# Statistics of the second half between the steps of the first normalisation, and the second block's stack in two halves

## The chip, the cores and the metric

The kernel runs on the eight cores of one Trainium2 chip, without a collective between them. A core has the engines TensorE (PE in the rows, its weight loads PEld), VectorE (DVE), ScalarE (ACT), GpSimd (POOL) and SyncE (SP, which here only starts transfers). Each engine takes its own instructions in the order in which they are written; between engines there are semaphores. The metric is the device time of the slowest core in microseconds (us).

## The reference

The input x is 1 x 256 x 96 x 96 in float32: 256 channels of 9216 pixels. Two layers follow each other.

```python
def _gn(v, G=32, eps=1e-5):                     # normalise 8 channels x 9216 pixels at a time
    g = v.reshape(B_, G, C_ // G, H_, W_)
    return ((g - mean(g)) / sqrt(var(g) + eps)).reshape(v.shape)

x = x + _L0_conv_ref(_gn(x), Wq, bq, Wk, bk, Wv, bv)
x = x + _L1_conv_ref(_gn(x), Wc, bc, Woff, boff, Wwt, bwt)

# layer 0: the absolute values are quantised to 255 levels per channel (least and greatest value),
#          a low band of their 2-D spectrum is kept (high_pass mask), the magnitude FQ goes on
fuse_Query = conv1x1(FQ, Wq, bq); Fuse_Q_mask = max over rows of fuse_Query.reshape(H, C*W)
fuse_Value = conv1x1(fuse, Wv, bv)
return fuse_Value + fuse_Value * mask           # the softmax over an axis of length 1 gives ones
# layer 1: per pixel 4 heads sample the projected image bilinearly at offsets that come from x
```

## The kernel before

The program has two blocks with a barrier between them; this is the part that the change touches.

**First block, load and statistics.** The channels are two halves of 128 (index t = 0, 1), the pixels 18 chunks of 512. SP starts the transfers of x in pieces (`PIECES`: six of three chunks for t = 0; five of three chunks, one of two and one of one for t = 1), with the matrix `group`, the weights `wv` and a bias between the halves. DVE takes `bn_stats` of every chunk as its piece lands (`chunk_stats(t)`, line 379). `normalise(t)` is a generator with three parts. Its first part merges the 18 results (`bn_aggr`, L388). Its second waits for the group means from PE (`mean_out`) and makes the group variance (L393 to L396). Its third waits for ScalarE's square root (`std_out`) and makes the reciprocal (L399), the shift (L401, which signals `norm_ready`) and the scaled weights in a high and a low part (L404, L405, which signals `wv_ready`). In the kernel before all three parts for t = 0 run before the first `bn_stats` of t = 1.

**PE** has idle products on a mask of zeros (`idle_turns`, L640), which compute nothing that is used, around the two products of each normalisation (`group_sums`, L611 and L615). Before everything it waits for `group` (`c_landed`). Then come the products of v: `v_half(n, 0)` for six units as soon as `wv_ready` is 1, and `v_half(n, 1)` when it is 2.

**GpSimd** makes the low parts of x: for t = 0 in six pieces (L521, 128x1536), of which the fifth waits for `norm_ready`, for t = 1 in 18 chunks (L534, 128x512), the first of which waits until every piece of t = 1 has landed. From the third chunk on each waits for the products of an earlier one (`v_psum`). The first L534 also releases SP's next loads (`ring_ready`; `ana`, 1736 KB, is the first of them).

**Extremes and levels.** ScalarE writes |x normalised| to a ring of four buffers, DVE reads each twice: `greatest` (L413) and `least` (L418), nine times for each half, then `scales` makes the quantisation. The first pair, `greatest(0, 0)` and `least(0, 0)`, stands between the parts of the second normalisation. Then levels are rounded (L443), turned on PE (L681) and multiplied with a basis (L689).

**Second block, its start.** DVE copies the coefficients out of PSUM (`coef_ready`). PE sums them with two products of 256 columns each into one PSUM bank (L1415, `summed`). DVE makes the stack from it in two halves, cb = 0 and 1 (L981, L982, `stack_ready`). `parts(n)` (L1350) are the synthesis products of chunk n; ScalarE squares them (L1216, L1217), DVE adds (L991), ScalarE takes the root (L1223); `queries(n, h)` (L1371) multiplies the root with Wq on top of a bias that `bias_rows` (L1336) puts in the bank, for n = 0 within `queries`. `busy` (L1333) are products that nobody uses. After that come 18 chunks in which PE is busy nearly throughout.

The order of the work is written out by hand; no scheduler moves anything. The part of DVE's order that the change moves:

```python
for _ in chunk_stats(0): pass
for _ in normalise(0): pass
for _ in chunk_stats(1): pass
second_norm = normalise(1)
next(second_norm); greatest(0, 0); next(second_norm); least(0, 0); next(second_norm)
```

Of the kernel before, what the change touches and what calls it, by code (L numbers as in the profile page):

```python
# [27 lines left out]
P = 128  # L28
# [118 lines left out]
def build(nc, x, WqT, bq, WvT, bv, WpT, bp, own_grid, own_first, out):  # L147
# [8 lines left out]
    with ExitStack() as ctx:  # L156
# [47 lines left out]
        with ExitStack() as c0:  # L204
# [29 lines left out]
            with ExitStack() as c1:  # L234
# [103 lines left out]
                with nc.Block(no_gpsimd_drain=True) as block:  # L338
# [26 lines left out]
                    def _(dve):  # L365
# [88 lines left out]
                        for _ in chunk_stats(0):  # L454
                            pass
                        for _ in normalise(0):
                            pass
                        for _ in chunk_stats(1):
                            pass
                        second_norm = normalise(1)  # L460
                        next(second_norm)
                        greatest(0, 0)
                        next(second_norm)
                        least(0, 0)
                        next(second_norm)
                        dve.wait_ge(norm_ready, CB)
# [18 lines left out]
                    def _(pool):  # L485
# [30 lines left out]
                        for i, n in enumerate(PIECES[0]):  # L516
                            here = slice(FIRST_OF[0][i] * CHUNK, (FIRST_OF[0][i] + n) * CHUNK)
                            pool.wait_ge(high_ready, i + 1)
                            if i == len(PIECES[0]) - 2:
                                pool.wait_ge(norm_ready, 1)  # L520
                            G.tensor_tensor(x_parts[:, 1, here], xs[:, 0, here], x_parts[:, 0, here].bitcast(F32),  # L521
                                            ALU.subtract).then_inc(low_ready, 1)


                        for i in range(len(PIECES[1])):
                            pool.wait_ge(x_landed[1][i], 16)
                        for c in range(NCH):
                            if c < HIGHS:
                                pool.wait_ge(first_high_ready, c + 1)
                            else:  # L530
                                pool.wait_ge(high_landed[c % HIGHS], 16 * (c // HIGHS))
# [72 lines left out]
                    def _(pe):  # L604
                        T = nc.tensor
                        pe.wait_ge(c_landed, 16)

# [35 lines left out]
                        pe.wait_ge(stats_done, NCH - 4)  # L643
                        idle_turns(8)
                        group_sums(0)
                        idle_turns(9)
# [60 lines left out]
            with ExitStack() as c3:  # L707
# [179 lines left out]
                with nc.Block(no_gpsimd_drain=True) as block:  # L887
# [84 lines left out]
                    def _(dve):  # L972
                        V = nc.vector
                        V.tensor_copy(coef[:, :], ps[0:STACK, 6, 0:CB * P]).then_inc(coef_ready, 1)

                        dve.wait_ge(summed, 1)
                        both = ps[0:STACK, 4, :].rearrange("p (a n) -> p a n", a=2)
                        r = slice(2 * ROWS, STACK)
                        for cb in range(CB):
                            here = slice(cb * P, (cb + 1) * P)  # L980
                            link(dve, V.tensor_copy(stack[:, :, here], both[:, :, here]))  # L981
                            V.tensor_tensor(stack[r, :, here], both[r, :, here], stack[r, :, here].bitcast(F32), ALU.subtract) \  # L982
                                .then_inc(stack_ready, 1)
# [341 lines left out]
                    def _(pe):  # L1325
# [28 lines left out]
                        def queries(n, h):  # L1354
# [9 lines left out]
                            else:  # L1364
                                if n >= 1:
                                    pe.wait_ge(max_done, 2 * n)
                                bias_rows(4 + h)
                            for i in range(2 * h, 2 * h + 2):
# [44 lines left out]
                        pe.wait_ge(coef_ready, 1)  # L1413
                        for i in range(2):
                            m = T.matmul(ps[0:STACK, 4, i * C:(i + 1) * C], sel[:, i, :], coef[:, :], start=True, stop=True)  # L1415
                        m.then_inc(summed, 1)
                        busy(7, 4)
                        parts(0)
                        busy(7, 5)
                        for n in range(NCH):  # L1420
# [182 lines left out]
```

## Time and profile before

| | |
|---|---|
| runs, us | 321.82, 321.98, 323.74; median 321.98 |
| the profiled execution: time, us | 323.49 |
| its span (first to last instruction, slowest core, core 1), us | 321.7 |
| spans of the eight cores, us | 315.1 to 321.7 |
| busy: PE, DVE, ACT, POOL | 82%, 81%, 61%, 47% of the span |
| first block ends, second begins, us from the span's start | 119.3 |

The profile is one execution on the chip, read on its slowest core. Times in rows are us from the start of the span. "Idle before" is the time in which the engine did nothing just ahead of an instruction, with what ended it behind an arrow. In a row of several instructions (x18) the duration is that of all of them; the durations of single instructions overlap by some hundredths, so the pitch (the time from start to start) is a little less than the duration.

### The profile page before, as it was taken

How to read it: one execution, taken by the hardware profiler on the slowest of the kernel's cores; microseconds unless marked ns; L12 is line 12 of the kernel's file. 1: busy time of each engine (PE TensorE's matmuls, PEld its weight loads, DVE VectorE, ACT ScalarE, POOL GpSimd, SP SyncE). 2: the span in 40 equal slices, each digit the busy share in tenths (PEclk: the TensorE clock that was granted, in tenths of full speed). 3: DMA queues.
4: the chain of work that ended last, by engine and by line, in shares of the span. 5: the costliest groups of instructions: out<-in, count | busy, mean ns of one | idle time of the engine just before them, and what ended most of it. 6: DMA issues, size and time to landing. Idle time of an engine off the chain costs nothing.

```text
span 321.7 us, 4210 instructions; the slowest of 8 cores (315.1 to 321.7 us)
## 1 busy us (share of the span) xinstructions
PE 264.5 (82%) x1322; PEld 199.7 (62%) x1322; DVE 259.7 (81%) x509; ACT 194.7 (61%) x336; POOL 149.8 (47%) x144
## 2 busy tenths in 40 slices
PE   0036598999968989999999999999779869786696
PEld 0013456888857864878888888887436746554475
DVE  1676989999978965577989989998985569998593
ACT  2555217898888936888898989985234174215010
POOL 6985607676620001204554636456433746865310
PEclk9999959999997999999999999999995567959599
DMA  6999374433310105220588676766894999999971
GB/s 153 304 297 331 130 260 98 92 86 92 94 24 2 24 4 123 64 51 24 155 226 238 207 217 205 225 215 226 296 301 128 261 297 335 304 334 309 309 265 49
DMA packets 34531, 59.19 MB, mean 184 GB/s; under 512 B 3307, under 2 KB 24590, under 8 KB 34382
## 3 DMA queue, kind: packets, MB, share of 16 engines
q1 hardware_dynamic: 25294, 32.84, 31.7%
q0 software_dynamic: 9216, 26.09, 29.1%
q8 instruction: 11, 0.18, 0.2%
q14 instruction: 10, 0.08, 0.1%
HBM read 38.66 MB, written 20.25 MB: 183 GB/s over the span
## 4 chain that ended last, share of the span: by engine, by line
PE 33%; DMA 14%; DVE 7%; POOL 4%; issue 3%; ACT 1%; DVEq 0%; POOLq 0%; ACTq 0%
PE ps L1371 19%; DMA xs<-table,index 7%; DMA v<-table,index 7%; PE ps L1350 5%; PE ps L1406 4%; POOL v L967 3%; DVE stats L1034 2%; PE ps L1392 1%; DVE v L1027 1%; DVE wq L1162 1%; PE ps L1336 1%; PE ps L1380 1%; PE ps L1538 1%; DVE xs L1062 0%; DVE small L1069 0%
## 5 line engine op out<-in xcount | busy, mean ns | idle before, releaser
L1371 PE MATMUL ps<-wq,s_ring 128*128 128x256 f32 x288 | 67.8, 380 | 0.1
L952 POOL TENSOR_TENSOR xs<-xs,v 128x512 f32<-128x512 f32 x34 | 43.8, 1307 | 46.2 <-DVE v L1027 46.0
L1371 PEld LDWEIGHTS ps<-wq,s_ring 128*128 128x128 f32 x288 | 54.0, 191 | 7.5 <-issue 0.9
L569 ACT ACTIVATE a_ring<-xs,small 128x1024 f32<-128x1024 f32 x36 | 42.9, 1236 | 3.1 <-PE ps L681 1.8
L640 PE MATMUL ps<-pick_mask 128*128 128x512 bf16 x37 | 13.9, 535 | 24.4 <-DMA group<-const_group 21.2
L991 DVE TENSOR_TENSOR s_ring<-sq_ring,ps 128x512 f32<-128x512 f32 x36 | 24.2, 683 | 7.9 <-ACT ps L1217 6.8
L379 DVE BATCH_NORM_STATS2 stats<-xs 128x6 f32<-128x512 f32 x36 | 22.0, 676 | 10.0 <-DMA xs<-in_x_dram 10.0
L967 POOL DMA_INDIRECT v<-table,index x18 | 19.3, 1073 | 19.3 <-DVE index L1107 9.2
L576 ACT ACTIVATE v<-ps,small 128x512 f32<-128x512 f32 x36 | 22.8, 684 | 7.7 <-PE ps L633 7.7
L999 DVE TENSOR_REDUCE row_max<-ps 128x16 f32<-128x512 f32 x36 | 24.6, 683 | 3.3 <-PE ps L1371 3.3
L232 POOL DMA_DIRECT2D syn_ring<-const_syn x18 | 9.6, 535 | 34.2 <-PE ps L1350 18.0
L1216 ACT ACTIVATE sq_ring<-ps 128x512 f32<-128x512 f32 x36 | 21.5, 597 | 6.6 <-PE ps L1350 6.5
L1246 ACT COPY stage<-ps 128x512 f32<-128x512 f32 x36 | 20.3, 578 | 8.6 <-PE ps L1406 8.6
L1027 DVE SCALAR_TENSOR_TENSOR v<-ps,v 128x1024 f32<-128x1024 f32 x18 | 22.0, 1222 | 4.2 <-PE ps L1392 4.2
L967 POOL DMA_INDIRECT xs<-table,index x18 | 18.7, 1039 | 13.0 <-DMA xs<-table,index 10.9
L1223 ACT ACTIVATE s_ring<-s_ring 128x512 f32<-128x512 f32 x36 | 22.6, 630 | 2.4 <-DVE s_ring L991 2.4
L1350 PE MATMUL ps<-syn_ring,stack 96*128 96x512 f32 x72 | 23.3, 442 | 0.6 <-DVE s_ring L991 0.2
L521 POOL TENSOR_TENSOR x_parts<-xs,x_parts 128x1536 fp32r<-128x1536 f32 x6 | 20.7, 3480 | 5.6 <-DVE small L401 5.1
L640 PEld LDWEIGHTS ps<-pick_mask 128*128 128x128 bf16 x37 | 4.6, 138 | 29.9 <-DMA group<-const_group 21.2
L1162 DVE SCALAR_TENSOR_TENSOR wq<-xs,weights,wq 128x256 f32<-128x256 f32 x44 | 18.8, 480 | 5.0 <-DMA xs<-table,index 4.7
L413 DVE TENSOR_REDUCE mxs<-a_ring 128x1 f32<-128x1024 f32 x18 | 21.8, 1210 | 0.2
L418 DVE TENSOR_REDUCE mns<-a_ring 128x1 f32<-128x1024 f32 x18 | 21.8, 1209 | 0.0
(190 smaller groups left out, 607.2 us busy)
## 6 DMA issues: line engine op xcount, KB each, us to landing
table<-stage SPq DMA_DIRECT2D x72, 256.0 KB, 3.1
xs<-in_x_dram SPq DMA_DIRECT2D x11, 768.0 KB, 15.9
syn_ring<-const_syn POOLq DMA_DIRECT2D x18, 192.0 KB, 4.5
syn_ring<-in_x_dram POOLq DMA_DIRECT2D x8, 256.0 KB, 3.1
ana<-const_ana SPq DMA_DIRECT2D x1, 1736.0 KB, 8.0
high_ring<-in_x_dram POOLq DMA_DIRECT2D x6, 256.0 KB, 3.0
out_dram<-own SPq DMA_DIRECT2D x4, 256.0 KB
xs<-in_x_dram SPq DMA_DIRECT2D x1, 512.0 KB, 19.5
```

The source lines that it names most:

```text
L379: V.bn_stats(stats[:, t, j, :], xs[:, t, j * CHUNK:(j + 1) * CHUNK]).then_inc(stats_done, 1)
L569: S.activation(a_ring[i % RING][:, :], xs[:, t, j * QCH:(j + 1) * QCH], ACT.Abs, scale=column(scale)[:, t:t + 1], bias=column(bias)[:, t:t ...
L576: S.activation(v[:, ob, c * CHUNK:(c + 1) * CHUNK], ps[:, v_bank(CB * c + ob), :], ACT.Identity, bias=column("bvp")[:, ob:ob + 1]).then_in ...
L952: nc.gpsimd.tensor_tensor(xs[:, cb, here], xs[:, cb, here], v[:, cb, here], ALU.add) \
L967: nc.gpsimd.indirect_dma_start(places[a], None, table, bass.IndirectOffsetOnAxis(ap=index[:, t, k:k + 1], axis=0)) \
L991: V.tensor_tensor(s2_ring[n % 2][cb][:, :], sq_ring[cb][:, :], ps[:, 2 * cb + 1, :], ALU.add).then_inc(s2_ready, 1)
L999: V.tensor_reduce(row_max[n // 3 % 2][:, n % 3, 2 * h:2 * h + 2, :], ps[:, 4 + h, :].rearrange("p (t g r) -> p t r g", t=2, r=BLOCKS), AX_ ...
L1027: V.scalar_tensor_tensor(v[:, :, columns(n)], both, 1.0, v[:, :, columns(n)], ALU.add, ALU.mult).then_inc(y_ready, 1)
L1162: V.scalar_tensor_tensor(part_sum[n % 2], corner, weight, part_sum[n % 2], ALU.mult, ALU.add).then_inc(added, 1)
L1223: S.activation(s2_ring[n % 2][cb][:, :], s2_ring[n % 2][cb][:, :], ACT.Sqrt).then_inc(root_ready, 1)
L1350: m = T.matmul(ps[:, 2 * cb + i, :], stack[:, i, cb * P:(cb + 1) * P], syn_ring[n % 2][0:STACK, :], start=True, stop=True)
L1371: m = T.matmul(o, s2_ring[n % 2][kb][:, i * P:(i + 1) * P], wq[:, kb, :], start=False, stop=kb == CB - 1, skip_group_check=True)
```

## The change

- DVE: the second part of `normalise(0)` runs after the first `bn_stats` of t = 1, the third after the third of them; the other 15 follow. In the second normalisation `greatest(0, 0)` moves behind the second part and `least(0, 0)` behind the third.
- GpSimd: the fifth piece of L521 waits for `wv_ready` in place of `norm_ready`; each L534 waits for its own piece of x in place of all of them.
- PE, first block: the wait for `group` moves behind the first eight idle turns.
- Second block: the sums are made and signalled by halves, into two banks; DVE waits for each half; the bias rows of the first chunk move from `queries(0, h)` to the place behind `parts(0)`; `busy` has 2 and 3 in place of 4 and 5 products.

The diff, without its unchanged parts:

```diff
-                        for _ in normalise(0):
-                            pass
-                        for _ in chunk_stats(1):
-                            pass
+                        first_norm = normalise(0)
+                        next(first_norm)
+                        for j, _ in enumerate(chunk_stats(1)):
+                            if j in (0, 2):
+                                next(first_norm)
                         second_norm = normalise(1)
+                        next(second_norm)
                         next(second_norm)
                         greatest(0, 0)
                         next(second_norm)
                         least(0, 0)
-                        next(second_norm)
...
                             if i == len(PIECES[0]) - 2:
-                                pool.wait_ge(norm_ready, 1)
+                                pool.wait_ge(wv_ready, 1)
...
-                        for i in range(len(PIECES[1])):
-                            pool.wait_ge(x_landed[1][i], 16)
                         for c in range(NCH):
+                            if c in FIRST_OF[1]:
+                                pool.wait_ge(x_landed[1][FIRST_OF[1].index(c)], 16)
...
-                        pe.wait_ge(c_landed, 16)
...
                         idle_turns(8)
+                        pe.wait_ge(c_landed, 16)
                         group_sums(0)
...
-                        dve.wait_ge(summed, 1)
-                        both = ps[0:STACK, 4, :].rearrange("p (a n) -> p a n", a=2)
                         r = slice(2 * ROWS, STACK)
                         for cb in range(CB):
                             here = slice(cb * P, (cb + 1) * P)
-                            link(dve, V.tensor_copy(stack[:, :, here], both[:, :, here]))
+                            dve.wait_ge(summed, cb + 1)
+                            both = ps[0:STACK, 4 + cb, 0:2 * P].rearrange("p (a n) -> p a n", a=2)
+                            link(dve, V.tensor_copy(stack[:, :, here], both))
...
                                 if n >= 1:
                                     pe.wait_ge(max_done, 2 * n)
-                                bias_rows(4 + h)
+                                    bias_rows(4 + h)
...
-                        for i in range(2):
-                            m = T.matmul(ps[0:STACK, 4, i * C:(i + 1) * C], sel[:, i, :], coef[:, :], start=True, stop=True)
-                        m.then_inc(summed, 1)
-                        busy(7, 4)
+                        for cb in range(CB):
+                            for i in range(2):
+                                m = T.matmul(ps[0:STACK, 4 + cb, i * P:(i + 1) * P], sel[:, i, :],
+                                             coef[:, cb * P:(cb + 1) * P], start=True, stop=True)
+                            m.then_inc(summed, 1)
+                        busy(7, 2)
                         parts(0)
-                        busy(7, 5)
+                        for h in range(2):
+                            bias_rows(4 + h)
+                        busy(7, 3)
```

VectorE, behind the aggregate of the first half (L388); `small` holds the per-channel columns, `stats` the chunk statistics:

```order
+L379 BN_STATS stats<-xs 128x6
 L393 TENSOR_TENSOR small<-small,ps 128x1
 L394 TENSOR_TENSOR small<-small 128x1
 L395 COPY small<-ps 128x1
 L396 TENSOR_TENSOR small<-small 128x1
+L379 BN_STATS stats<-xs 128x6 x2
 L399 RECIPROCAL small<-small 128x1
 L401 SCALAR_TENSOR_TENSOR small<-small 128x1
 L404 TENSOR_SCALAR wv_high<-wv,small 128x256
 L405 SCALAR_TENSOR_TENSOR wv_low<-wv,small,wv_high 128x256
-L379 BN_STATS stats<-xs 128x6 x18
+L379 BN_STATS stats<-xs 128x6 x15
```

Three of the eighteen statistics of the second half now stand inside the first normalisation, one ahead of its second part and two ahead of its third.

VectorE, the second normalisation from the end of its second part (L396); L413 is `greatest(0, 0)`, which stood ahead of L393, L418 is `least(0, 0)`, and L468 or L469 adds the bias of v:

```order
 L396 TENSOR_TENSOR small<-small 128x1
-L418 TENSOR_REDUCE mns<-a_ring 128x1
+L413 TENSOR_REDUCE mxs<-a_ring 128x1
 L399 RECIPROCAL small<-small 128x1
 L401 SCALAR_TENSOR_TENSOR small<-small 128x1
 L404 TENSOR_SCALAR wv_high<-wv,small 128x256
 L405 SCALAR_TENSOR_TENSOR wv_low<-wv,small,wv_high 128x256
-L468 TENSOR_TENSOR small<-small,ps 128x2
+L418 TENSOR_REDUCE mns<-a_ring 128x1
+L469 TENSOR_TENSOR small<-small,ps 128x2
```

Between L396 and L399 there is still one reduction, and the other now stands behind the scaled weights, ahead of the addition.

TensorE at the start of the second block, before (L1336 bias rows, L1333 `busy`, L1415 the sums, L1350 `parts`, L1371 `queries`):

```order
L1336 MATMUL ps<-bqs,ones 128x512
L1333 MATMUL ps<-ones 128x512 x2
L1415 MATMUL ps<-coef,late_first 96x256 x2
L1333 MATMUL ps<-ones 128x512 x4
L1350 MATMUL ps<-syn_ring,stack 128x512 x4
L1333 MATMUL ps<-ones 128x512 x5
L1350 MATMUL ps<-syn_ring,stack 128x512 x4
L1336 MATMUL ps<-bqs,ones 128x512
L1371 MATMUL ps<-wq,s_ring 128x256 x4
L1336 MATMUL ps<-bqs,ones 128x512
L1371 MATMUL ps<-wq,s_ring 128x256 x4
```

and in the changed kernel (the same lines are L1337, L1334, L1417, L1351 and L1372 there):

```order
L1337 MATMUL ps<-bqs,ones 128x512
L1334 MATMUL ps<-ones 128x512 x2
L1417 MATMUL ps<-coef,late_first 96x128 x4
L1334 MATMUL ps<-ones 128x512 x2
L1351 MATMUL ps<-syn_ring,stack 128x512 x4
L1337 MATMUL ps<-bqs,ones 128x512 x2
L1334 MATMUL ps<-ones 128x512 x3
L1351 MATMUL ps<-syn_ring,stack 128x512 x4
L1372 MATMUL ps<-wq,s_ring 128x256 x8
```

The two sums have become four of half the width, and the two bias rows that stood in front of each half of the first queries now stand ahead of the second chunk's parts.

## Rows read from the trace of the kernel before

**Rows 1.** The page's first line.
```profile
span 321.7 us, 4210 instructions; the slowest of 8 cores (315.1 to 321.7 us)
```

**Rows 2.** Timeline, VectorE: start, us, engine, line, operation, count, [idle before <-releaser].
```profile
22.82 0.64 DVE L388 BATCH_NORM_AGGREGATE small<-stats 128x2 f32<-128x108 f32 x1
25.08 0.15 DVE L393 TENSOR_TENSOR small<-small,ps 128x1 f32<-128x1 f32 x1 [1.62 <-PE ps L611]
...
27.25 0.16 DVE L399 RECIPROCAL small<-small 128x1 f32<-128x1 f32 x1 [1.56 <-ACT small L551]
...
27.91 3.58 DVE L405 SCALAR_TENSOR_TENSOR wv_low<-wv,small,wv_high 128x256 fp32r<-128x256 f32 x1
31.41 10.77 DVE L379 BATCH_NORM_STATS2 stats<-xs 128x6 f32<-128x512 f32 x18
42.21 0.64 DVE L388 BATCH_NORM_AGGREGATE small<-stats 128x2 f32<-128x108 f32 x1
...
45.77 0.17 DVE L399 RECIPROCAL small<-small 128x1 f32<-128x1 f32 x1
...
46.43 0.49 DVE L405 SCALAR_TENSOR_TENSOR wv_low<-wv,small,wv_high 128x256 fp32r<-128x256 f32 x1
47.89 0.16 DVE L468 TENSOR_TENSOR small<-small,ps 128x2 f32<-128x2 f32 x1 [0.97 <-PE ps L658]
47.96 1.21 DVE L413 TENSOR_REDUCE mxs<-a_ring 128x1 f32<-128x1024 f32 x1
...
91.37 0.75 DVE L443 TENSOR_SCALAR a_ring<-a_ring,small 128x1024 f32<-128x1024 f32 x1
```

**Rows 3.** One line's instructions: two of x's transfers, t = 1, pieces 0, 4.
```profile
L347 SPq DMA_DIRECT2D xs<-in_x_dram x1: 622/622/622, 8.0 to 8.0; - x1
DMA to landing us min/median/max: 17.5/17.5/17.5
...
L347 SPq DMA_DIRECT2D xs<-in_x_dram x1: 1922/1922/1922, 15.1 to 15.1; - x1
DMA to landing us min/median/max: 20.2/20.2/20.2
```

**Rows 4.** Timeline, GpSimd.
```profile
27.76 7.11 POOL L521 TENSOR_TENSOR x_parts<-xs,x_parts 128x1536 fp32r<-128x1536 f32 x2 [5.14 <-DVE small L401]
37.42 2.49 POOL L534 TENSOR_TENSOR low_ring<-xs,syn_ring 128x512 fp32r<-128x512 f32 x2 [2.55 <-DMA xs<-in_x_dram]
```

**Rows 5.** Timeline, TensorE.
```profile
39.27 3.04 PE L640 MATMUL ps<-pick_mask 128*128 128x512 bf16 x9 [3.25 <-DVE stats L379]
...
47.64 0.48 PE L631 MATMUL ps<-syn_ring,wv_high 128*128 128x512 f32 x1
...
49.12 0.39 PE L631 MATMUL ps<-syn_ring,wv_high 128*128 128x512 f32 x1
...
91.92 0.39 PE L633 MATMUL ps<-syn_ring,wv_low 128*128 128x512 f32 x1
```

**Rows 6.** Timeline, TensorE of core 7.
```profile
47.55 0.63 PE L633 MATMUL ps<-syn_ring,wv_low 128*128 128x512 f32 x1
```

**Rows 7.** Windows: stretch, us, busy us of each engine, granted clock, DMA, GB/s.
```profile
42.90:47.60 4.70, 4.69 (x19) 3.03 (x19) 3.86 (x10) 1.50 (x2) 0.00 (x0) 0.55 0.87 325
```

**Rows 8.** Chain that ended last, in order of time: start, us, what.
```profile
120.14 0.88 PE ps L1415 x4
...
126.48 0.38 PE ps L1336
...
128.59 0.22 PE ps L1336
...
152.77 0.87 PE ps L1406 x8
```

**Rows 9.** Timeline, ScalarE, the second root of the first chunk.
```profile
125.71 0.63 ACT L1223 ACTIVATE s_ring<-s_ring 128x512 f32<-128x512 f32 x1 [0.21 <-DVE s_ring L991]
```

**Rows 10.** The page's transfers: engine, operation, KB, median us from issue to landing.
```profile
ana<-const_ana SPq DMA_DIRECT2D x1, 1736.0 KB, 8.0
```

More of the change, by code:

```diff
@@ L980, in _ @@
                             here = slice(cb * P, (cb + 1) * P)
-                            link(dve, V.tensor_copy(stack[:, :, here], both[:, :, here]))
-                            V.tensor_tensor(stack[r, :, here], both[r, :, here], stack[r, :, here].bitcast(F32), ALU.subtract) \
+                            dve.wait_ge(summed, cb + 1)
+                            both = ps[0:STACK, 4 + cb, 0:2 * P].rearrange("p (a n) -> p a n", a=2)
+                            link(dve, V.tensor_copy(stack[:, :, here], both))
+                            V.tensor_tensor(stack[r, :, here], both[r, :, :], stack[r, :, here].bitcast(F32), ALU.subtract) \
                                 .then_inc(stack_ready, 1)
```

## The prediction

> **What bounds the kernel now.** I read the page first: PE and DVE are each busy for some four fifths of a 321.7 us span [rows 1], so no engine is the bound everywhere and each stage has to be read for itself. The chain that ended last came second. It reaches back only to the barrier at 119.3 us and consists of PE's work through the 18 chunks, later of the gathers. So whatever brings the first chunk's queries forward moves all that follows. For the first block I read the engines' timelines instead, and there DVE is the line that has no gaps: the first aggregate at 22.82, the second at 42.21, the extremes from 47.96, and then reductions back to back until the levels begin at 91.37 [rows 2]. PE's products of v run beside them and end with the one that starts at 91.92 [rows 5], half a microsecond from DVE's start of the levels. So the two are level, and a gain has to reach both. What the reader should look for is how DVE spends the time from 23.46 (end of the first aggregate) to 42.21.
>
> **First normalisation.** Now it takes from 23.46 to 31.41. DVE is idle for 1.62 (PE's group mean) and 1.56 (the square root), and L405, the low part of the weights, takes 3.58 us. The same instruction takes 0.49 in the second normalisation [rows 2]. What differs is GpSimd: the signal of L401 starts its fifth L521 at 27.76, and L405 ends about when that one does, half of 7.11 us later [rows 4]. Then 18 statistics follow in 10.77, 0.60 each. The second of the two L521 lies beside the first third of them, so I take 0.60 beside GpSimd's work too.
>
> In the changed kernel, on core 1:
> - The statistic of chunk 0 stands ahead of the group mean, and its piece, issued at 8.0, lands 17.5 later, at 25.5 [rows 3]. So DVE, free at 23.46, waits 2.0 us there. This is later than the 25.08 at which it takes the mean now: the first part of the reordering is a loss of about one microsecond. With the chunk, 26.1.
> - The four operations of the second part take 0.61 (from 25.08 to 1.56 ahead of 27.25): 26.7.
> - The root comes 1.56 later, at 28.3. Two statistics (1.2) fit within that.
> - L399 to the start of L405 takes 0.66, L405 now 0.49, since GpSimd waits for it: 29.4, in place of 31.41.
> - Nine statistics (chunks 3 to 11) would end at 34.8. Piece 4, issued at 15.1, lands at 35.3 [rows 3], and six statistics follow: the second aggregate starts at 38.9. The last piece has landed by 37.4, when it releases GpSimd [rows 4]. One statistic behind it is 38.0, so it doesn't decide.
>
> The gain is 42.21 - 38.9 = **3.3 us**. Bounds: without the wait for piece 4 it is 3.8. If that piece lands a microsecond later, it is 2.3. PE's wait for `group` behind the idle turns costs nothing and could give one microsecond to the group mean, but DVE waits for x there in any case, so I count nothing.
>
> **GpSimd.** Its two L521 start at 29.4 in place of 27.76, so they end at 36.5. The two L534 (2.49) follow at once and end at 39.0, against 39.91 now [rows 4]. PE wants them with the first product of the second half, at 47.64 now [rows 5] and 44.3 then. With 5 us of cover the waits by pieces are worth nothing, and the later L521 costs nothing. Without that cover it would be the 1.6 us of the later start.
>
> **Second normalisation.** From its aggregate to `greatest(0, 1)` it takes 5.75 now (42.21 to 47.96). `greatest` still lies ahead of the root and in its shadow. `least` (about 1.2) leaves that shadow and goes behind L405, where DVE now waits 0.97 for PE [rows 2]. The net is a loss of **0.2 us**. If the group mean came as late as the first one (1.62), `greatest` would end 0.4 behind the root, so the bound is 0.6. For DVE that leaves 3.1 us. PE's products hang on the root and on L401, so they come 3.3 earlier.
>
> **Second block.** The sums take 0.88 [rows 8]. With half of them done first, DVE can start up to 0.44 earlier. If a product of 128 columns took as long as one of 256, it would be nothing. The nearest row of 128 columns, the turns of L1406, has 0.11 apiece where the four records of the sums have 0.22 for 256, so the time goes with the columns and I take 0.4. DVE needs the second half only after its first two operations, so it waits no more. The bias rows stand twice on the path, at 0.38 and 0.22 [rows 8]. The second root ends at 126.34 [rows 9], ahead of the 126.48 at which the first of them starts, so the root doesn't take its place as the limit. Counted at the 0.22 that back-to-back products take, the two give 0.44, at most 0.60. Moved, they fill the place of `busy` products and cost nothing. Together **0.8 us**, between 0.4 and 1.0.
>
> **Sum.** 3.3 - 0.2 + 0.8 = 3.9 us: the span goes from 321.7 to 317.8. The profiled execution took 323.49, 1.5 above the median of the runs, with a span of 321.7. I take the difference off the median, 321.98: **318.1 us**.
>
> **Rivals.**
> 1. *PE's clock is at its lower level when the products of v start.* Between its last product of the first half and the idle turns PE stood idle for 3.25 us [rows 5], and in the window up to 47.60 the granted clock was 0.55, near the lower of its levels (1.2 of 2.4 GHz), although PE was busy throughout [rows 7]. On core 1 it was back for the products of v: one takes 0.39 [rows 5]. On core 7 it was not: 0.63 [rows 6]. The change keeps that idle stretch and moves the products 3.3 us up, so they may meet the slow stretch. A stretch of 4.7 us at the lower level holds seven or eight of 0.63, each 0.24 late: 1.8 us for PE. DVE isn't slowed, but PE and DVE are level at the end of the stage, so nearly all of it counts: 319.9. For it: core 7. Against it: on core 1 the clock came back while PE did the same idle turns, which move up as well. The Trainium skill, "TensorE: Matmul & The Clock Gate", section "HAM oscillation — how this bites in real kernels", says that idle gaps throttle PE again at each return. By it the clock falls here as now, which the window agrees with.
> 2. *The landings, or another core, decide.* The slowest core is the one that counts, and x lands at its own time on each. If piece 4 lands a microsecond later and the second normalisation loses its 0.6, the first block gives 1.7 and the sum is 2.5: 319.5. The other way, a core 1 with earlier landings gives 3.8, and the upper bounds of the second block 1.0: 317.4 or a little less.
> 3. *Slower: the early `ana` load holds up x.* The first L534 releases it, and now starts by 36.5 in place of 37.42, on cores with early landings sooner. It moves 1736 KB, 8.0 us to landing [rows 10]. If it took bandwidth from another core's last pieces, the statistics there would stand still. Held for the whole 8.0, the second aggregate would start at 46.9, 4.7 later than now, and the time would be 321.98 + 4.7 + 0.2 - 0.8 = 326.1. It decides from a delay of 4 us on, half a load. Against it: on core 1 the L534 ends after x has landed.
> 4. *GpSimd's later work meets the second normalisation.* Its L534 end at 39.0, and DVE's next operation of two inputs follows the aggregate, which ends at 39.5. With half a microsecond of overlap more, DVE waits for at most one L534 (1.2 us): 319.3. The Trainium skill, "GPSIMD Engine Reference", section "1. Specifications", names DVE instructions with two SBUF inputs as those that contend with GpSimd. By it L405 is slow now for the reason above, and the trace agrees (3.58 against 0.49).
>
> **Chances.** The forecast 0.62 (317.0 to 319.0), the clock 0.13, landings or overlap with a smaller gain (319.0 to 320.5) 0.15, a gain above 5 us 0.05, slower or no change 0.05. The range is 316.8 to 320.4. It leaves out the largest gains, the worst of the small ones and the slow case, some 0.15. A measurement of this kernel can tell about 1%, 3.2 us, from no change. Faster by more than that is below 318.8, which nearly all of the forecast and the large gains are: 0.62. Within 1%: 0.34. Slower: 0.04.
>
> **What would show it.** Right: L405 of the first half at 0.5 us; an idle stretch of about 2 us ahead of the first statistic of t = 1; the second aggregate at 38.9 (core 1); `greatest(0, 1)` at 44.9, the levels at 88.3; the second block's first queries 0.8 closer to its start; and from there to the end the same length as now. Wrong: L405 still above 3 us; a second aggregate that waits for x beyond 40; products of v at 0.63 for long; PE's last v product later than DVE's levels by more than now; or the 18 chunks growing by what the start gave.

## The result, and the profile after

The changed kernel took 318.8 us (median of 4 runs, 317.83 to 333.75) beside 322.1 for the kernel before on the same chip: a ratio of 0.9871, 95% interval 0.9837 to 0.9904. The profiled execution took 317.83. On the three other chips of the experiments some cores stood at a granted clock near 0.86 and took some 15 us longer, in 50 of 52 runs with any part of the changed first block and in 20 of 48 runs without, for a reason that stays open, so whole programs were slower there with the change (on the first of them 334.2 by medians, and 323.0 before), and for the experiments I give stages, and mean spans over the other cores ("undisturbed"; 318.2 for the kernel before on each chip). The gain in program time is thus shown by the first pair alone. Such mean spans can be almost a microsecond off: from the first query product to the end the changed kernel took 193.4 in its first profile and 192.7 on the four undisturbed cores of its second. So small differences are taken from stages.

The page's first line of the changed kernel (before: [rows 1]):

```profile
span 316.0 us, 4208 instructions; the slowest of 8 cores (311.1 to 316.0 us)
```

The slowest core is now core 3. Its VectorE timeline (before: [rows 2]; columns as there):

```profile
21.84 0.64 DVE L388 BATCH_NORM_AGGREGATE small<-stats 128x2 f32<-128x108 f32 x1
23.69 0.69 DVE L379 BATCH_NORM_STATS2 stats<-xs 128x6 f32<-128x512 f32 x1 [1.21 <-DMA xs<-in_x_dram]
24.30 0.14 DVE L393 TENSOR_TENSOR small<-small,ps 128x1 f32<-128x1 f32 x1
...
26.65 0.48 DVE L405 SCALAR_TENSOR_TENSOR wv_low<-wv,small,wv_high 128x256 fp32r<-128x256 f32 x1
27.05 5.65 DVE L379 BATCH_NORM_STATS2 stats<-xs 128x6 f32<-128x512 f32 x9
33.02 3.65 DVE L379 BATCH_NORM_STATS2 stats<-xs 128x6 f32<-128x512 f32 x6 [0.32 <-DMA xs<-in_x_dram]
36.71 0.64 DVE L388 BATCH_NORM_AGGREGATE small<-stats 128x2 f32<-128x108 f32 x1
...
40.67 1.22 DVE L418 TENSOR_REDUCE mns<-a_ring 128x1 f32<-128x1024 f32 x1
42.00 0.16 DVE L469 TENSOR_TENSOR small<-small,ps 128x2 f32<-128x2 f32 x1
42.07 1.21 DVE L413 TENSOR_REDUCE mxs<-a_ring 128x1 f32<-128x1024 f32 x1
...
86.76 0.75 DVE L443 TENSOR_SCALAR a_ring<-a_ring,small 128x1024 f32<-128x1024 f32 x1
```

L405 has fallen from 3.58 to 0.48. The idle stretches of the first normalisation are down to a wait for piece 0 (1.21). `least` (L418) now stands right ahead of L469, which starts 0.11 behind its end (41.89), where 0.97 of waiting stood; on the six cores with full clock in this stretch it does not wait at all. GpSimd's timeline shows the price of the short L405, a fifth L522 that starts only behind L405 (before: [rows 4]):

```profile
27.28 6.94 POOL L522 TENSOR_TENSOR x_parts<-xs,x_parts 128x1536 fp32r<-128x1536 f32 x2 [4.94 <-DVE wv_low L405]
34.15 2.53 POOL L535 TENSOR_TENSOR low_ring<-xs,syn_ring 128x512 fp32r<-128x512 f32 x2
```

TensorE's timeline (before: [rows 5]) and two windows of the same core (columns as in [rows 7]):

```profile
33.77 2.12 PE L640 MATMUL ps<-pick_mask 128*128 128x512 bf16 x9 [2.12 <-DVE stats L379]
37.40 0.38 PE L611 MATMUL ps<-small,group 128*128 128x1 f32 x2 [1.52 <-DVE small L388]
...
42.32 0.63 PE L632 MATMUL ps<-low_ring,wv_high 128*128 128x512 f32 x1
...
46.12 0.39 PE L632 MATMUL ps<-low_ring,wv_high 128*128 128x512 f32 x1
```

```profile
36.00:41.70 5.70, 4.28 (x19) 2.65 (x20) 4.98 (x13) 0.26 (x1) 0.68 (x1) 0.78 0.90 319
41.70:46.00 4.30, 4.30 (x11) 3.43 (x12) 4.19 (x6) 2.48 (x4) 0.99 (x2) 0.50 0.23 63
```

After standing idle for 2.12 and 1.52 us TensorE starts its products of v at a granted clock of 0.50, 1.2 of 2.4 GHz. They take 0.63 each until 46.1. This holds on cores 1 and 3; on the six others they take 0.39 from the start.

The chain at the start of the second block (before: [rows 8]):

```profile
115.52 0.45 PE ps L1417 x4
...
117.02 0.73 PE ps L1351 x2
...
120.70 0.74 PE ps L1351 x2
121.45 0.67 PE ps L1372 x2
```

The four sums pass in 0.45 instead of 0.88 (L1417 was L1415), and neither half has a bias row (L1337, before L1336) ahead of its queries.

Stages, as means over the eight cores of the two profiled executions, in us:

| stage | before | after | difference | forecast |
|---|---|---|---|---|
| start to landing of piece 4 | 33.93 | 33.60 | -0.32 | 0 |
| to the second aggregate | 7.33 | 3.72 | -3.61 | -3.3 |
| to `greatest(0, 1)` | 5.41 | 5.22 | -0.19 | +0.2 |
| to the levels | 43.53 | 44.15 | **+0.62** | 0 |
| to the copy of the scales | 27.95 | 27.84 | -0.11 | 0 |
| to the first query product | 7.37 | 6.73 | -0.64 | with the next: -0.8 |
| to the end | 193.82 | 193.43 | -0.39 | 0 |
| span, mean of cores | 319.34 | 314.69 | -4.64 | -3.9 |

The line in bold is the one that nobody ordered. On every core one operation of 128x1 in `scales(0)` has grown from 0.16 to 1.46 to 1.78 us, on cores 1 and 3 a second one in `scales(1)` stayed at 1.16, and on the six others that one is gone; before, each core had one of 1.15 to 1.29 in `scales(1)`, and core 7 alone one of 0.94 in `scales(0)`. In the kernel before, `scales(0)` falls into a gap of GpSimd (core 1; VectorE, then GpSimd):

```profile
67.17 0.16 DVE L432 TENSOR_TENSOR small<-small 128x1 f32<-128x1 f32 x1
```

```profile
65.41 1.31 POOL L534 TENSOR_TENSOR low_ring<-xs,syn_ring 128x512 fp32r<-128x512 f32 x1
67.61 0.57 POOL L512 DMA_DIRECT2D high_ring<-in_x_dram  x1 [0.88 <-PE ps L633]
```

In the changed kernel it does not. VectorE and GpSimd of core 0 there, in one timeline each:

```profile
61.45 0.16 DVE L429 TENSOR_TENSOR small<-small 128x1 f32<-128x1 f32 x1
...
62.03 1.78 DVE L432 TENSOR_TENSOR small<-small 128x1 f32<-128x1 f32 x1
```

```profile
61.88 0.57 POOL L513 DMA_DIRECT2D high_ring<-in_x_dram  x1 [0.88 <-PE ps L633]
62.47 1.30 POOL L535 TENSOR_TENSOR low_ring<-xs,syn_ring 128x512 fp32r<-128x512 f32 x1
```

L432 begins while GpSimd issues a transfer and ends (63.81) with the L535 behind that (63.77).

### The profile page after: what moved, and what is told of

Same layout as the page of the kernel before. It is cut to its first block, busy times and chain, and to the rows that moved or that the text cites. A ratio compares the mean times of both kernels' runs of the same rounds, so it can differ in the third digit from the quotient of the medians.

```text
span 316.0 us, 4208 instructions; the slowest of 8 cores (311.1 to 316.0 us)
## 1 busy us (share of the span) xinstructions
PE 262.7 (83%) x1322; PEld 196.6 (62%) x1322; DVE 258.4 (82%) x509; ACT 194.7 (62%) x336; POOL 148.8 (47%) x144
## 4 chain that ended last, share of the span: by engine, by line
PE 33%; DMA 20%; DVE 3%; POOL 2%; issue 2%; ACT 1%; SPq 1%; POOLq 0%; DVEq 0%; ACTq 0%
PE ps L1372 19%; DMA v<-table,index 10%; DMA xs<-table,index 10%; PE ps L1351 5%; PE ps L1407 4%; POOL xs L953 1%; DMA table<-stage 1%; PE ps L1393 1%; POOL v L968 1%; DVE v L1028 1%; PE ps L1381 1%; PE ps L1543 1%; PE ps L1337 1%; SPq L909 0%; SPq L907 0%
## 5 line engine op out<-in xcount | busy, mean ns | idle before, releaser
L1372 PE MATMUL ps<-wq,s_ring 128*128 128x256 f32 x288 | 67.7, 380 | 0.1
L953 POOL TENSOR_TENSOR xs<-xs,v 128x512 f32<-128x512 f32 x34 | 43.8, 1306 | 46.3 <-DVE v L1028 46.1
L1372 PEld LDWEIGHTS ps<-wq,s_ring 128*128 128x128 f32 x288 | 53.9, 191 | 7.8 <-issue 1.4
L640 PE MATMUL ps<-pick_mask 128*128 128x512 bf16 x37 | 10.9, 439 | 21.1 <-DVE stats L379 21.1
L1493 PE MATMUL ps<-v,stage 128*128 128x256 f32 x48 | 17.8, 506 | 8.3 <-DMA v<-table,index 4.9
L1351 PE MATMUL ps<-syn_ring,stack 96*128 96x512 f32 x72 | 23.4, 442 | 0.6 <-DVE s_ring L992 0.2
L522 POOL TENSOR_TENSOR x_parts<-xs,x_parts 128x1536 fp32r<-128x1536 f32 x6 | 20.6, 3452 | 5.1 <-DVE wv_low L405 4.9
L413 DVE TENSOR_REDUCE mxs<-a_ring 128x1 f32<-128x1024 f32 x18 | 21.8, 1210 | 0.1
L418 DVE TENSOR_REDUCE mns<-a_ring 128x1 f32<-128x1024 f32 x18 | 21.8, 1209 | 0.0
L1407 PE MATMUL ps<-ident,xs 128*128 128x128 f32 x144 | 19.3, 276 | 2.7 <-POOL xs L953 2.5
```

The lines of the kernel that those rows point to most:

```text
L953: nc.gpsimd.tensor_tensor(xs[:, cb, here], xs[:, cb, here], v[:, cb, here], ALU.add) \
L1351: m = T.matmul(ps[:, 2 * cb + i, :], stack[:, i, cb * P:(cb + 1) * P], syn_ring[n % 2][0:STACK, :], start=True, stop=True)
L1372: m = T.matmul(o, s2_ring[n % 2][kb][:, i * P:(i + 1) * P], wq[:, kb, :], start=False, stop=kb == CB - 1, skip_group_check=True)
L1407: m = T.transpose(ps[:, 6 + h, a * C + cb * P:a * C + (cb + 1) * P], xs[:, cb, at:at + P], ident[:, :])
```

## The experiments

**1. The wait alone.** The kernel before, with one line of the change.

```diff
-                                pool.wait_ge(norm_ready, 1)
+                                pool.wait_ge(wv_ready, 1)
```

> The kernel before with one edit: the fifth piece of L521 waits for wv_ready. Theory 1 (the stall of L405 was the loss, and x's landing is the floor whichever way the statistics stand): L405 at 0.49, the 18 statistics start 3.1 us earlier and wait for x instead, the second aggregate starts 2.5 to 4 us earlier than in the kernel before on the same kind of landings (4.3 to 5.3 us behind the landing of piece 4 becomes 3.7), and the time falls by 2.5 to 3.3 us: 318.8 to 319.6. Theory 2 (the statistics between the steps carry the gain, by filling the 1.62 and 1.56 us of waiting): at most half of that, 320.5 or more.

VectorE, then GpSimd, of core 1:

```profile
26.32 0.48 DVE L405 SCALAR_TENSOR_TENSOR wv_low<-wv,small,wv_high 128x256 fp32r<-128x256 f32 x1
26.72 10.77 DVE L379 BATCH_NORM_STATS2 stats<-xs 128x6 f32<-128x512 f32 x18
37.52 0.64 DVE L388 BATCH_NORM_AGGREGATE small<-stats 128x2 f32<-128x108 f32 x1
```

```profile
26.95 6.93 POOL L521 TENSOR_TENSOR x_parts<-xs,x_parts 128x1536 fp32r<-128x1536 f32 x2 [4.32 <-DVE wv_low L405]
```

L405 takes 0.48 on all cores, and the second aggregate follows piece 4 by 4.43 in the mean, 2.9 less than before. That is most of the 3.6, as theory 1 had it. Its floor, x's landing, is reached on core 7 alone: on the seven others the 18 statistics run without a gap, and 3.72 becomes 3.86 to 5.25. 18 undisturbed spans of its other runs have a mean of 314.4, against 318.2 before and 314.4 of the changed kernel beside them. Why the line alone does as well there as the whole change stays open. A long operation in `scales(0)` does not part the two, since this profile has one of 1.47 to 1.49 on every core (where TensorE's products of v take 0.43).

**2. All but the wait.** The same line the other way, in the changed kernel.

> The changed kernel with the fifth piece of L521 waiting for norm_ready again. Theory 1: L405 is held again for some 3 us (3.4 to 3.6), the 15 remaining statistics run without a wait for x and end 1.5 to 2 us later than in the changed kernel, so the second aggregate starts about 40.5, and the time is 319.5 to 320.5, half of the gain lost. Theory 2: the time stays within 0.5 us of the changed kernel, since the three statistics that were moved cover the stall.

VectorE, then GpSimd, of core 3:

```profile
27.43 3.59 DVE L405 SCALAR_TENSOR_TENSOR wv_low<-wv,small,wv_high 128x256 fp32r<-128x256 f32 x1
...
39.96 0.64 DVE L388 BATCH_NORM_AGGREGATE small<-stats 128x2 f32<-128x108 f32 x1
```

```profile
27.28 7.12 POOL L522 TENSOR_TENSOR x_parts<-xs,x_parts 128x1536 fp32r<-128x1536 f32 x2 [4.94 <-DVE small L401]
```

L405 is back at 3.59. It begins 0.15 behind the first of the two L522 (3.46) and ends 0.28 behind it. The aggregate follows piece 4 by 6.25 (mean of six cores), so the new order of statistics gives 1.1 us without the wait, and 0.7 (4.43 to 3.72) with it. The mean span is 316.8 (40 cores), so 1.4 of the 3.8 are left, which is theory 1 again.

**3. The second block alone.** The kernel before, with the halves, the moved bias rows and the shorter `busy`; and, as a second kernel, with the halves only:

```diff
-                            m = T.matmul(ps[0:STACK, 4, i * C:(i + 1) * C], sel[:, i, :], coef[:, :], start=True, stop=True)
+                                m = T.matmul(ps[0:STACK, 4 + cb, i * P:(i + 1) * P], sel[:, i, :],
+                                             coef[:, cb * P:(cb + 1) * P], start=True, stop=True)
```

> The kernel before with the whole part of the change in the second block (sums of the scales by halves, bias rows of the first n moved behind the turn). First theory (the prediction's terms, as the changed kernel's trace has them): from the copy of the scales to the first query product 7.37 becomes 6.73 us, another 0.22 goes between the first and the second half of the queries' first blocks, the first and second normalisation stay as before (second aggregate near 42.2, from its extremes to the levels 43.4), so the time is 0.8 us under the kernel before. Rival: the 0.8 is not all seen at the end since the last stage waits for something else; then the turn-to-end stretch grows by what the start gains.

> The kernel before with the sums by halves alone, the bias rows and the busy products of TensorE left where they were. If the halves and the moved bias rows are worth what the prediction gave each (0.4 and 0.44), the copy of the scales is 6.97 us ahead of the first query product, against 7.37 before and 6.73 with both. If the halves carry all of it, 6.73; if the bias rows carry all of it, 7.37.

With both, the first query product comes 6.73 behind the copy of the scales on all eight cores; with the halves, 6.94 to 6.96. So the halves are worth 0.42 and the first bias row 0.22: in the chain of the second kernel (core 5) that row is still there, ahead of the first query product at 124.64.

```profile
123.67 0.73 PE ps L1350 x2
124.41 0.02 issue
124.43 0.38 PE ps L1336
```

The second row lies behind that product, between the two halves of the first queries. From the first query product to the next chunk's parts (L1350) the second kernel takes 3.48 on every core and the first 3.34, so this row is worth 0.14 and not another 0.22. That is 0.42 + 0.22 + 0.14 = 0.78, of which 0.64 lies ahead of the first query. The mean span of the first kernel, 317.3 (28 cores), is 0.9 under 318.2, but that of the second, 318.8 (14 cores), is above it, so spans do not resolve gains of this size. The first kernel's `scales(0)` has no long operation; the second's has one on core 6 alone (1.25), where the products of v take 0.63 at first.

**4. Scales without pairs.** In the changed kernel the four two-input operations of `scales` get their second input as a pointer scalar, as this one:

```diff
-                            link(dve, V.tensor_tensor(lrstd, rstd, sc, ALU.mult))
+                            link(dve, V.tensor_scalar(lrstd, rstd, sc, None, ALU.mult))
```

> The changed kernel with the four one-column operations of scales (ptp, lrstd, lnmr, low) written with the second column as a per-channel scalar operand and not as a second tensor; the values are the same. If the second tensor input is what waits for GpSimd's L535, no operation of scales takes over 0.3 us, and greatest(0, 1) to the first rounded levels takes 42.4 us on every core (43.9 to 44.7 in the changed kernel). If any DVE operation beside L535 waits, the long ones stay. For the time: if DVE decides when the levels start, it falls by 1 to 2 us against the changed kernel; if PE's products of v are level with it, as the prediction had it, the first turn waits for them and it falls by 0.3 to 1.0 us.

VectorE, then GpSimd, of core 7:

```profile
60.12 0.21 DVE L432 TENSOR_SCALAR small<-small 128x1 f32<-128x1 f32 x1
60.37 0.21 DVE L433 TENSOR_SCALAR small<-small 128x1 f32<-128x1 f32 x1
```

```profile
59.91 0.58 POOL L513 DMA_DIRECT2D high_ring<-in_x_dram  x1 [0.89 <-PE ps L633]
60.51 1.30 POOL L535 TENSOR_TENSOR low_ring<-xs,syn_ring 128x512 fp32r<-128x512 f32 x1
```

They begin inside GpSimd's issue, as L434 (60.62) does inside its L535, and take 0.21 as everywhere. From `greatest(0, 1)` to the levels it takes 42.84 on every core, where 43.9 to 44.8 stood. I expected 42.4: each operation now costs 0.05 more, which is 0.4 over both scales. But on cores whose products of v began at the lower clock (2, 3 and 4) the gain stops at TensorE. Core 2, VectorE and TensorE:

```profile
86.54 0.75 DVE L443 TENSOR_SCALAR a_ring<-a_ring,small 128x1024 f32<-128x1024 f32 x1
89.18 0.75 DVE L443 TENSOR_SCALAR a_ring<-a_ring,small 128x1024 f32<-128x1024 f32 x1 [1.89 <-ACT a_ring L570]
```

```profile
89.11 0.40 PE L633 MATMUL ps<-syn_ring,wv_low 128*128 128x512 f32 x1
89.35 1.26 PE L682 MATMUL ps<-identh,a_ring 128*128 128x128 f16 x16
```

The turn (L682) comes 2.81 behind the levels instead of 0.86: TensorE still has products of v to do. The mean span is 313.9 (32 cores) against 314.4 for the changed kernel.

**5. The same edit in the kernel before**, to separate the form from the collision.

> The kernel before with the scales' four operations in the form with a pointer scalar, nothing else. Its trace has one long operation on each core, of 1.15 to 1.31 us. If a two-input operation waits out GpSimd's and one with a pointer scalar does not, the extremes to the levels go from 43.4 to 42.84 us on every core and the time falls by 0.6 us; if the new form is what is faster whatever GpSimd does, the gain is the same as in the changed kernel, 1.1 us.

From `greatest(0, 1)` to the levels: 43.4 before, 42.85 here on every core, the 0.6 of the one long operation that there was. So the form alone is not faster; what it saves is the collision. The turn then follows the levels by 1.33 to 1.51 instead of 0.86 on seven cores, and up to the copy of the scales 71.48 becomes 70.74. The mean span is 317.7 (78 cores), 0.4 under 318.2; the ratio over the whole runs, 0.9984 (0.9939 to 1.003), is no difference that can be measured.

**6. Longer turns.** The changed kernel with 12 more empty turns of TensorE behind the early products of v, and 14 in place of 9 ahead of the group sums.

```diff
                             v_half(n, 0)
+                        idle_turns(12)
...
-                        idle_turns(9)
+                        idle_turns(14)
```

> The changed kernel with 12 empty turns of TensorE behind the products of v that start early, and 14 in place of 9 ahead of the second group sums, so that TensorE does not stand still while it waits for the second normalisation. If the slower clock of the products of v on cores 1 and 3 costs what rival 1 said, the eighteen products of the second v half pass at 0.39 us each on all cores, the second aggregate is 5.17 us ahead of its extremes on all cores and both cores lose one of their two long operations in the scales (44.7 becomes 43.9 us from extremes to levels): slowest span 0.8 us shorter. If the turns stand in the way of the sums instead, the second aggregate to extremes grows by up to 0.6 us on all cores.

TensorE of core 3:

```profile
31.87 7.01 PE L640 MATMUL ps<-pick_mask 128*128 128x512 bf16 x26
38.71 0.31 PE L611 MATMUL ps<-small,group 128*128 128x1 f32 x2
```

The turns stand in the way: the group sums come 1.2 behind the start of their aggregate (37.48), where 0.7 stood, and from that aggregate to `greatest(0, 1)` the eight cores take 5.61 to 9.05. Too many turns, then; whether they hold the clock, this profile does not show. The mean span is 315.5 (12 cores).

**7. Last pieces of one.** The changed kernel with finer transfers at the end of x.

```diff
-                PIECES = [[3] * 6, [3] * 5 + [2, 1]]
+                PIECES = [[3] * 6, [3] * 4 + [2, 1, 1, 1, 1]]
```

> The changed kernel with the second half of x in pieces of 3, 3, 3, 3, 2, 1, 1, 1, 1 channels blocks in place of 3, 3, 3, 3, 3, 2, 1. The last statistic of the second half waits for the last landing and then has one piece left: in the changed kernel six statistics of 0.61 us pass behind the last wait. If the landing of the pieces sets the second aggregate, pieces of one let the statistics follow closer and the aggregate comes up to 1 us earlier; if VectorE is already behind the landings (27.05 to 32.7 in one run without a gap but 0.3 us), it moves by 0.3 us at most, and two more transfers may land later by up to 0.5 us.

VectorE of core 2:

```profile
27.65 8.99 DVE L379 BATCH_NORM_STATS2 stats<-xs 128x6 f32<-128x512 f32 x15
36.68 0.64 DVE L388 BATCH_NORM_AGGREGATE small<-stats 128x2 f32<-128x108 f32 x1
```

The 15 statistics behind L405 run without a gap, on six of the eight cores. So VectorE's own work is the limit there, and what it waits for pieces behind L405 in the changed kernel, 0 to 0.62 on its eight cores, is all that finer pieces could give. The second aggregate starts at 36.9 in the mean of the four undisturbed cores, the changed kernel's at 36.9 and 37.3 in two profiles, so no gain is shown; the mean span is 314.2 (14 cores).

**8. The changed kernel twice more.**

> The changed kernel once more, beside the three that follow, with two questions. First: in its first profile the stage from greatest(0, 1) to the first rounded levels (L443) took 43.9 to 44.7 us on the eight cores, against 43.4 in most of the kernel before, because one of the one-column operations with two inputs in scales(0) took 1.5 to 1.8 us beside GpSimd's L535. If that is a matter of where DVE and GpSimd now stand to each other, it comes again: 43.9 or more on at least six cores. If it was chance in that one execution, most cores show 43.4. Second: the time, 317.8 to 319 against 322.

> The changed kernel once more: 43.9 to 44.0 us from the extremes to the levels on cores with one long operation in the scales, 44.7 on those with two, where the products of v began at half clock; L405 0.48 us; the time about 3.5 us under the kernel before.

The first (four undisturbed cores) has 44.0 to 44.8 from `greatest(0, 1)` to the levels, one long operation on two cores and two on the two whose products of v began at half clock, L405 at 0.48 and 6.74 to the queries, as in the first profile. Of the second, eight undisturbed spans have 314.7 in the mean.

**9. Both repairs.** The scales without pairs, beside a smaller dose of turns (5 behind the early products, 11 ahead of the sums); and the scales alone again.

> The changed kernel with both: the scales' four 128x1 operations take one input from SBUF and the other as a pointer scalar, and TensorE has 5 empty turns behind the early products of v and 11 in place of 9 ahead of the second group sums. With the scales alone changed, the extremes to the levels took 42.84 us on every core, but on three cores the products of v began at half clock (first nine and a half of them 3.97 us instead of 2.17) and the queries' turn came 2.8 to 3.2 us behind the levels instead of 0.86. If a TensorE that stands still ahead of the sums is what lowers its clock, and the turns fill that without standing in the sums' way, the first products take 2.17 us on all undisturbed cores, the turn follows the levels by 0.86 on all, and the cores' mean is 0.5 us under that of the scales alone; if the turns stand in the way, the second aggregate to extremes is 5.5 us or more in place of 5.17.

> The same kernel as scales_without_pairs, once more beside the others: 42.84 us from the extremes to the levels on every core, no long operation in the scales, and 0.86 us from the levels to the turn except on cores whose products of v began at half clock (2.8 to 3.2). On undisturbed cores about 0.5 us under the changed kernel in the mean.

TensorE of core 1, and a window of it:

```profile
34.60 3.63 PE L640 MATMUL ps<-pick_mask 128*128 128x512 bf16 x16
38.45 0.38 PE L611 MATMUL ps<-small,group 128*128 128x1 f32 x2 [0.22 <-DVE small L388]
...
42.30 0.39 PE L632 MATMUL ps<-low_ring,wv_high 128*128 128x512 f32 x1
```

```profile
42.00:46.00 4.00, 3.00 (x14) 2.14 (x13) 4.00 (x5) 2.97 (x4) 2.02 (x3) 1.00 0.97 329
```

The sums wait for VectorE, not for the turns, and the granted clock is 1.00 where the changed kernel's core 3 had 0.50. All six undisturbed cores start their products of v at full clock, have no long operation and a turn 0.85 to 0.91 behind the levels. From `greatest(0, 1)` to the copy of the scales they take 70.25, against 71.99 in the changed kernel and 71.48 before. One core of the six (core 0) needed 5.79 to `greatest(0, 1)`, so the dose is about the largest that fits. The mean span is 312.5 (30 cores, 314.8 the longest), under 313.6 (18 cores) with the scales alone, 314.7 (8) changed and 318.2 before, all on the same chip. Of the undisturbed cores with the scales alone (10 in two profiles that show this stretch so), four had begun at half clock; 0 of 6 after 4 of 10 fits the idle stretch as a cause, without settling it: in the changed kernel core 7 idled for 2.20 and 1.52 us around its nine turns and kept the full clock. The gain of this kernel for a whole program is not shown: its runs took 332.0 to 335.8.

## Why the prediction was right, and where it wasn't

- **L405 and GpSimd's wait: right, and shown.** Forecast 0.49, measured 0.48; the line alone brings it there, and without the line it is 3.59.
- **The second aggregate: right in mechanism, somewhat small.** Forecast 3.64 behind the landing of piece 4 (38.9 less 35.26), measured 3.72 on every core. The gain on the stage before is 3.61 rather than 3.3, as the mean of before was 7.33 where core 1 had 6.95. The absolute 38.9 became 36.71 since piece 4 landed 2.3 us earlier on the core that was slowest this time. The wait ahead of the first statistic is 1.2 there instead of 2.0, also by landing.
- **Second normalisation: the term was mis-sized.** Forecast a loss of 0.2, measured a gain of 0.19. The loss that was counted is there: `least`, some 1.2, now stands where VectorE waited 0.97 ([rows 2]). What the term left out is the place that `greatest` came from, ahead of the group mean. VectorE of core 1 before, then of core 3 now:

```profile
42.89 1.22 DVE L413 TENSOR_REDUCE mxs<-a_ring 128x1 f32<-128x1024 f32 x1
44.03 0.15 DVE L393 TENSOR_TENSOR small<-small,ps 128x1 f32<-128x1 f32 x1
```

```profile
37.89 0.16 DVE L393 TENSOR_TENSOR small<-small,ps 128x1 f32<-128x1 f32 x1 [0.54 <-PE ps L611]
```

  From the aggregate's start to L393 it was 1.82 and is 1.18, as a wait of 0.54 is shorter than `greatest`. Cores that had 5.10 before (there the wait at L468 was 0.43, on core 4) now have 5.17, those with 5.7 before now 5.17 or 5.36.
- **GpSimd "costs nothing": right at its place only.** Its first L535 end at 36.7 on core 3, 5 us ahead of the first product. **The step that failed is the next one, the levels 43.4 behind `greatest(0, 1)`**, which the prediction took over as unchanged. With `least` behind L405 the products of v on six cores come 0.5 us earlier against the aggregate (4.24 on core 0, 4.78 before on core 4), and the extremes do not: the first product starts 0.92 ahead of `greatest(0, 1)`, where 0.32 stood. GpSimd's pairs of issue and L535 (1.87 of every 2.77 us) follow TensorE's products, so they moved into the 1.3 us of `scales(0)`, where before they had left a gap. On cores 1 and 3 the products start 0.32 ahead as before, and it is their slow start (0.63 each) that moves the pairs, as on core 7 before. Cost: 0.62 in the mean, 1.3 on cores 1 and 3. Experiments 4 and 5 show the mechanism of the wait: in the new form 75 operations in one profile each of experiments 4 and 9, and 31 in that of experiment 5, began inside an L535 or L534, and none was long. That it is the place of the products that decides, the profiles bear out: with the old order and products at 0.39 from the start, none of 22 cores (7 before, 15 in experiment 3) has a long operation in `scales(0)`, and both cores with products at 0.63 have one (0.94 and 1.25); with the new order, and without the wait (experiment 2), each core has one of 1.47 to 1.79; and experiment 1, in the old order but with products at 0.43, has one on each core too. It is rival 4's kind of collision, some 20 us later than rival 4 looked.
- **Rival 1 happened, on two cores.** The products of v took 0.63 for eight of them, with 0.77 ahead and some 0.54 behind, where seven or eight had been worked out. Its price of 1.8 is seen only where VectorE is repaired: 2.81 instead of 0.86 in experiment 4. In the changed kernel VectorE's 1.3 hid most of it.
- **Second block: right, with the second bias row too large.** 0.42 for the halves (forecast 0.4), 0.22 and 0.14 for the two bias rows (0.44): 0.78 in all.
- **The sum.** 3.9 was forecast for the span, 4.64 came in the mean of cores and 5.7 on the slowest: 3.61 + 0.19 - 0.62 + 0.64 and the landing's 0.32, a tenth ahead of the copy of the scales and 0.39 behind the first query. Of the last, 0.14 is the second bias row; the rest is not traced, in a stage that takes 191.2 to 195.2 on the cores of one execution. By medians the gain is 3.3 (322.1 to 318.8). That it lies so near 3.9 is in part luck, as it rests on misses of both signs: 0.3 and 0.4 too little for the two normalisations, 0.6 too much for the stage up to the levels; and the two profiled executions, 323.49 and 317.83, differ by more than the medians.

## What to carry to other kernels

Look for an instruction that takes several times longer in one place than in another, and ask which engine's instruction ends with it: here one wait, moved by one signal, gave most of the gain of a large edit. When you move one engine's work by half a microsecond, check everything small that a second engine does in the gaps of a third, all the way along the stage, since a collision moves too. And when two engines are level, the repair of one gives little until the other is repaired: by mean spans 0.5 and 1.1 us on two chips for the scales alone, 2.2 with the turns.

## What was not expected of the hardware

- A VectorE operation with two inputs in SBUF waits out GpSimd's instruction whatever its own size: 128x1 took 0.94 to 1.79 us instead of 0.16, 128x256 3.58 instead of 0.48. Among the operations of `scales` four got by beside an L534: those L433 of the kernel before that start within 0.003 of it took 0.16. With a pointer scalar as second input it took 0.21, inside GpSimd's L535 too, and statistics and reductions with one input ran at their usual 0.60 (start to start) and 1.21.
- It begins to wait during GpSimd's issue of a transfer already. In the changed kernel eight of eleven that began inside the 0.57 of L513 lasted until the L535 behind it was done; the three that got by began in its first 0.13. The Trainium skill, "SBUF — State Buffer", section "SBUF: two separate sides", has the two engines share a port pair that whoever starts first keeps for the whole instruction. The length of the wait agrees (63.81 against 63.77 above), but L432's record starts 0.44 ahead of that L535, so by the trace the order of starts against the L535 alone does not decide.
- TensorE's clock, at 0.50 after 2.12 and 1.52 us of idling around nine empty turns, was 1.00 after 16 turns in a row and one gap of 0.22 behind them (core 3 of the changed kernel, core 1 of experiment 9). The Trainium skill, "TensorE: Matmul & The Clock Gate", section "HAM oscillation — how this bites in real kernels", says that a TensorE with idle gaps is throttled again at each return, which this pair of windows agrees with. But core 7 of the changed kernel had the same gaps and its products at 0.39, so the gaps alone don't decide.
